# A decoder layer whose feed forward gets PSUM columns of its own, fp32 quantised rows and a written-out order of calls

## What was changed

The feed forward's transposes write fp32 into bank 6, a half tile at a time, and its down product uses columns 256 to 511 of bank 7. DVE no longer writes the quantised rows as bf16: they stay fp32 with the rounding constant `MAGIC` still added, and ACT subtracts it as it copies the transposed rows out of PSUM (`take`). The gain of the first two products moves from POOL to DVE and is taken from the row before the normalisation; the root mean square comes out of the layernorm's variance, with one wider `pow`, so `square_x` and `rms_x` go. All 16 copies `xturned` are on ACT (before: the first 6 on DVE). The loop over steps is replaced by a list of calls for each engine.

```diff
-                          ("xg", 2 * E), ("xq", 2 * E), ("xqt", 4 * R), ("hq", F), ("hqt", 4 * R), ("yout", 2 * E)])
+                          ("xg", 4 * E), ("xqt", 4 * R), ("hqt", 4 * R), ("yout", 2 * E)])
         junk = D["junk"][0:R, :]
         th = D["th"][0:R, :].rearrange("p (a n) -> p a n", a=2)
         hg = D["hg"][0:R, :].rearrange("p (a h n) -> p a h n", a=2, h=2)
         hraw = D["hraw"][0:R, :].rearrange("p (a n) -> p a n", a=2)
-        xg = D["xg"][0:R, :].rearrange("p (g e) -> p g e", g=2)
-        xq = D["xq"][0:R, :].bitcast(BF16).rearrange("p (a g e) -> p a g e", a=2, g=2)
+        xg = D["xg"][0:R, :].rearrange("p (a g e) -> p a g e", a=2, g=2)
         xqt = D["xqt"].bitcast(BF16).rearrange("p (a g c s) -> p a g c s", a=2, g=2, c=EC)
...
-            def context_out(t):
-
-                pe.wait_ge(s_xo, 2 * t + 2)
-                if t >= 1:
-                    pe.wait_ge(s_xres, t)
-                for p in range(XP):
+            def context_out(t, half):
+
+                if half == 0:
+                    pe.wait_ge(s_xo, 2 * t + 2)
+                for p in range(4 * half, 4 * half + 4):
                     last = mm(bank[7][0:R, 0:E], ctxt[:, p, t * R:(t + 1) * R], wvo[:, p, :], start=(p == 0), stop=(p == XP - 1))
-                last.then_inc(s_xy, 1)
-
+                if half:
+                    last.then_inc(s_xy, 1)
 
             def turn_x(t):
 
-                pe.wait_ge(s_xq, t + 1)
-                if t >= 1:
-                    pe.wait_ge(s_xqt, t)
-                ob = bank[6][:, :].bitcast(BF16)
                 for g in range(2):
+                    pe.wait_ge(s_xq, 2 * t + g + 1)
                     for c in range(EC):
                         i = g * EC + c
-                        last = turn(ob[:, i * R:(i + 1) * R], xq[:, t % 2, g, c * P:(c + 1) * P], identb[0:R, 0:R])
+                        last = turn(bank[6][:, i * R:(i + 1) * R], xg[:, t % 2, g, c * P:(c + 1) * P], ident[0:R, 0:R])
                 last.then_inc(s_xqp, 1)
 
-            def up(t, hf):
-
-                k = 2 * t + hf
-                if hf == 0:
-                    pe.wait_ge(s_xqt, t + 1)
+            def up(k, taken):
+
+                t, hf = k // 2, k % 2
+                pe.wait_ge(s_take, taken)
                 if k == 0:
+                    pe.wait_ge(s_qi, 2 * XP)
+                    pe.wait_ge(s_qn, XP)
                     pe.wait_ge(s_wrnd, 4)
-                if hf == 0 and k >= 2:
-                    pe.wait_ge(s_h, max(2, k - 1))
-                elif hf == 1 and k != 3:
-                    pe.wait_ge(s_h, max(1, k - 1))
                 for g in range(2):
                     for c in range(EC):
                         last = mm(bank[up_banks(k)[g]][0:R, :], xqt[:, t % 2, g, c, :], wt[g][:, c, hf * 512:(hf + 1) * 512], start=(c == 0), stop=(c == EC - 1))
                 last.then_inc(s_uv, 1)
 
-            def turn_h(t):
-
-                pe.wait_ge(s_hq, 2 * t + 1)
-                if t >= 1:
-                    pe.wait_ge(s_hqt, t)
-                ob = bank[2][:, :].bitcast(BF16)
-                for k in range(8):
-                    if k == 4:
-                        pe.wait_ge(s_hq, 2 * t + 2)
-                    last = turn(ob[:, k * R:(k + 1) * R], hq[:, t % 2, k * P:(k + 1) * P], identb[0:R, 0:R])
+            def turn_h(k):
+
+                t, hf = k // 2, k % 2
+                pe.wait_ge(s_hq, k + 1)
+                for i in range(4):
+                    last = turn(bank[6][:, i * R:(i + 1) * R], hg[:, t % 2, hf, i * P:(i + 1) * P], ident[0:R, 0:R])
                 last.then_inc(s_hqp, 1)
 
-            def down(t):
-
-                pe.wait_ge(s_hqt, t + 1)
-                if t >= 1:
-                    pe.wait_ge(s_r3, t)
-                else:
+            def down(t, *taken):
+
+                if t == 0:
                     pe.wait_ge(s_wrnd, 6)
                 for k in range(8):
-                    last = mm(bank[0][0:R, 0:E], hqt[:, k, :], wt[2][:, k, :], start=(k == 0), stop=(k == 7))
+                    if k % 4 == 0:
+                        pe.wait_ge(s_take, taken[k // 4])
+                    last = mm(bank[7][0:R, E:2 * E], hqt[:, k, :], wt[2][:, k, :], start=(k == 0), stop=(k == 7))
                 last.then_inc(s_y3, 1)
...
-                for k in range(STEPS):
-                    if k < KS:
-                        xscores(k)
-                    if 0 <= k - 2 < KS:
-                        xturn(k - 2)
-                    for i in late_queries(k):
-                        query(i)
-                    if 0 <= k - 3 < KS:
-                        xvalues(k - 3)
-                    for t in tile(k, PE_OUT):
-                        context_out(t)
-                    for t in tile(k, PE_DOWN):
-                        if t == 0:
-                            pe.wait_ge(s_xpt, KS)
-                        down(t)
-                    for t in tile(k, PE_TURN_H):
-                        if t == 0:
-                            pe.wait_ge(s_xo, B)
-                        turn_h(t)
-                    for t in tile(k, PE_TURN_X):
-                        turn_x(t)
-                    for t in tile(k, PE_UP0):
-                        up(t, 0)
-                    for t in tile(k, PE_UP1):
-                        if t == 1:
-                            pe.wait_ge(s_xexp, KS)
-                        up(t, 1)
+                xscores(0)
+                query(12)
+                xscores(1)
+                query(13)
+                xscores(2)
+                query(14)
+                xturn(0)
...
+                xvalues(15)
+                pe.wait_ge(s_xres, 3)
+                context_out(3, 0)
+                context_out(3, 1)
+                pe.wait_ge(s_take, 2)
+                turn_x(2)
+                pe.wait_ge(s_take, 3)
+                turn_h(0)
+                pe.wait_ge(s_h, 4)
+                up(4, 3)
+                pe.wait_ge(s_xexp, KS)
+                up(5, 3)
+                pe.wait_ge(s_take, 4)
+                turn_x(3)
+                pe.wait_ge(s_h, 5)
+                up(6, 5)
+                pe.wait_ge(s_take, 5)
+                turn_h(1)
+                pe.wait_ge(s_h, 6)
+                up(7, 5)
+                pe.wait_ge(s_take, 6)
+                turn_h(2)
+                pe.wait_ge(s_xres, 4)
+                down(0, 4, 6)
+                pe.wait_ge(s_take, 7)
+                turn_h(3)
+                pe.wait_ge(s_r3, 1)
+                down(1, 7, 8)
+                pe.wait_ge(s_take, 8)
+                turn_h(4)
+                pe.wait_ge(s_take, 9)
+                turn_h(5)
+                pe.wait_ge(s_r3, 2)
+                down(2, 9, 10)
+                pe.wait_ge(s_take, 10)
+                turn_h(6)
+                pe.wait_ge(s_take, 11)
+                turn_h(7)
+                pe.wait_ge(s_r3, 3)
+                down(3, 11, 12)
...
+            def take(dst, src):
+
+                nc.scalar.activation(dst, src, ACT.Copy, bias=-MAGIC).then_inc(s_take, 1)
 
             def take_x(t):
                 act.wait_ge(s_xqp, t + 1)
                 if t >= 2:
                     act.wait_ge(s_uv, 2 * (t - 1))
-                copy(xqt[:, t % 2, :, :, :].rearrange("p g c s -> p (g c s)"), bank[6][:, :].bitcast(BF16)[:, 0:4 * R]).then_inc(s_xqt, 1)
+                take(xqt[:, t % 2, :, :, :].rearrange("p g c s -> p (g c s)"), bank[6][:, 0:4 * R])
...
-            def take_h(t):
-                act.wait_ge(s_hqp, t + 1)
+            def take_h(k):
+                t, hf = k // 2, k % 2
                 if t >= 1:
                     act.wait_ge(s_y3, t)
-                copy(hqt[:, :, :].rearrange("p k s -> p (k s)"), bank[2][:, :].bitcast(BF16)[:, 0:8 * R]).then_inc(s_hqt, 1)
+                act.wait_ge(s_hqp, k + 1)
+                take(hqt[:, 4 * hf:4 * hf + 4, :].rearrange("p k s -> p (k s)"), bank[6][:, 0:4 * R])
...
+                def xturned(k):
+                    act.wait_ge(s_xptp, k + 1)
+                    if k >= 2:
+                        act.wait_ge(s_xop, k - 1)
+                    copy(xpt[:, k % 2, :, :].rearrange("p h k -> p (h k)"), bank[0][:, 0:4 * R]).then_inc(s_xpt, 1)
...
             def add2(t):
                 v.wait_ge(s_xy, t + 1)
+                if t >= 2:
+                    v.wait_ge(s_x2, t - 1)
                 nc.vector.tensor_tensor(res[:, t % 2, :], bank[7][0:R, 0:E], x1[:, t, :], ALU.add).then_inc(s_xres, 1)
+
+            def stats2(t):
                 v.wait_ge(s_xres, t + 1)
                 row_stats(1, t, res[:, t % 2, :])
 
-            def norm2(t):
-                normal(1, t, res[:, t % 2, :], x2[:, t, :], s_ln)
-
-
-            def scale_x(t):
-                f = fs[:, t, :]
-                v.wait_ge(s_gx, t + 1)
-                nc.vector.tensor_reduce(f[:, 2:4], xg[:, :, :], AXX, ALU.max, apply_absolute_value=True).then_inc(s_xg, 1)
+            def gain_x(t):
```

(298 more changed lines are left out.)

299 lines of the change are left out of this document (163 added, 136 removed).

## What the kernel has to compute

```python
x = layernorm(x + self_attention(x))                       # 16 heads of 16
x = layernorm(x + cross_attention(x, ctx, seg))            # 16 heads, a window of 128 keys in this kernel's main branch
x = layernorm(x + ffn(x))

def _act_quant(x):
    scale = 127.0 / jnp.clip(jnp.max(jnp.abs(x), axis=-1, keepdims=True), 0.0001, None)
    return jnp.clip(jnp.round(x * scale), -128, 127) / scale
def _linear_bit(x, w, g):
    return _act_quant(_rmsnorm(x, g)) @ _ternary_quant(w).T
def ffn(x):                                                # w1, w2: 1024 x 256, w3: 256 x 1024
    return _linear_bit(jax.nn.silu(_linear_bit(x, w1, g1)) * _linear_bit(x, w2, g2), w3, g3)
```

## The kernel as it stood

| what | value |
|---|---|
| time, median of 3 (range) | 192.99 us (191.11 to 193.55) |
| the profiled execution: its own time, its span | 194.26 us, 192.4 us |
| busy: PE, DVE, ACT, POOL | 144.3 us (75%), 121.6 (63%), 94.8 (49%), 75.5 (39%) |
| chain that ended last: PE, DVE, issue, ACT, POOL | 43%, 19%, 16%, 11%, 7% of the span |
| mean granted PE clock over the whole span | 0.89 of full speed |

### Its profile

How to read it: one execution, slowest core, us unless ns; L and a number is a source line. 1 busy time by engine, 2 the same in 40 slices (tenths; PEclk the granted TensorE clock), 3 DMA queues, 4 the chain that set the end, 5 groups by cost and what they waited for, 6 DMA issues and landing times.

```text
span 192.4 us, 2894 instructions
## 1 busy us (share of the span) xinstructions
PE 144.3 (75%) x967; PEld 100.7 (52%) x967; DVE 121.6 (63%) x297; ACT 94.8 (49%) x266; POOL 75.5 (39%) x85
## 2 busy tenths in 40 slices
PE   6999979997998799999569999979708850064050
PEld 1446955555786578778347667647306630061040
DVE  3055463866499656999711465657899689908822
ACT  0236633656492359699664492975641143024110
POOL 6203921392124605565322380576381067103401
PEclk9999999999999999999958999999985896558555
DMA  5999999900000000000000000000000000000001
GB/s 166 383 346 279 409 244 400 309 18 5 2 0 0 3 0 0 0 3 0 2 0 0 2 3 2 0 0 0 0 0 3 0 24 24 2 5 24 0 3 29
DMA packets 5408, 12.94 MB, mean 67 GB/s; under 512 B 1661, under 2 KB 3294, under 8 KB 4750
## 3 DMA queue, kind: packets, MB, share of 16 engines
q1 hardware_dynamic: 5102, 12.19, 19.4%
q10 hardware_dynamic: 288, 0.52, 0.9%
HBM read 12.25 MB, written 0.46 MB: 66 GB/s over the span
## 4 chain that ended last, share of the span: by engine, by line
PE 43%; DVE 19%; issue 16%; ACT 11%; POOL 7%; DMA 2%; SPq 0%; POOLq 0%; DVEq 0%; ACTq 0%
PE banks L522 9%; PE banks L595 5%; PE banks L473 5%; PE banks L311 4%; PE banks L374 3%; ACT lower L854 3%; PE banks L612 3%; ACT big L688 2%; PE banks L422 2%; PE banks L383 2%; DMA lower<-in_wqk 2%; PE banks L593 2%; ACT w_t L721 2%; PE banks L441 2%; POOL big L1351 2%
## 5 line engine op out<-in xcount | busy, mean ns | idle before, releaser
L1396 POOL TENSOR_TENSOR lower<-lower,xrec 112x512 f32<-112x512 f32 x16 | 17.4, 1087 | 34.9 <-DVE xrec L1174 34.9
L688 ACT ACTIVATE lower<-banks 128x448 f32<-128x448 f32 (+2 forms) x31 | 15.1, 490 | 22.1 <-PE banks L311 11.3
L854 ACT ACTIVATE lower<-banks,xmax 112x128 f32<-112x128 f32 x64 | 22.6, 370 | 6.5 <-DVE xmax L1168 6.5
L1331 POOL TENSOR_TENSOR rstd<-veps,mhalf 112x1 f32<-112x1 f32 x12 | 6.8, 567 | 44.1 <-DVE veps L940 43.8
L311 PE MATMUL banks<-identb,stage 112*128 112x112 bf16 x48 | 4.6, 261 | 24.9 <-DVE stage L1149 24.9
L1168 DVE TENSOR_REDUCE xmax<-banks 112x4 f32<-112x512 f32 x16 | 11.0, 687 | 17.5 <-PE banks L595 17.2
L595 PE MATMUL banks<-ka,big 128*112 128x128 f32 x128 | 19.0, 293 | 0.0
L595 PEld LDWEIGHTS banks<-ka,big 128*112 128x112 f32 x128 | 15.6, 184 | 3.8 <-issue 3.8
L311 PEld LDWEIGHTS banks<-identb,stage 112*128 112x128 bf16 x48 | 3.7, 121 | 26.6 <-DVE stage L1149 19.6
L311 PE MATMUL banks<-cst,lower 112*128 112x112 f32 (+1 forms) x104 | 15.5, 274 | 2.6 <-POOL lower L1396 2.6
L688 ACT ACTIVATE stage<-banks 128x448 bf16<-128x448 bf16 (+1 forms) x8 | 5.6, 729 | 23.7 <-PE banks L311 23.7
(11 more groups left out here) (153 smaller groups left out, 326.6 us busy)
## 6 DMA issues: line engine op xcount, KB each, us to landing
stage<-in_w_o SPq DMA_DIRECT2D x1, 2048.0 KB, 13.2
stage<-in_w SPq DMA_DIRECT2D x2, 1024.0 KB, 17.0
stage<-in_w_ukuv SPq DMA_DIRECT2D x2, 512.0 KB, 7.9
kv_t<-in_kv_win SPq DMA_DIRECT2D x1, 1024.0 KB, 8.6
kv_n<-in_w SPq DMA_DIRECT2D x1, 1024.0 KB, 21.6
stage<-in_w_uq SPq DMA_DIRECT2D x1, 768.0 KB, 6.6
lower<-in_x_t ACTq DMA_DIRECT2D x2, 256.0 KB, 3.6
lower<-in_wqk SPq DMA_DIRECT2D x2, 256.0 KB, 4.2
```

What stands on the lines that cost most here:

```text
L688: return nc.scalar.activation(dst, src, ACT.Copy, scale=scale)
L854: last = nc.scalar.activation(xprob[:, k % 3, i, :], bank[4 + k % 2][0:R, i * WIN:(i + 1) * WIN], ACT.Exp, bias=xmax[:, k % 3, i:i + 1], a ...
L1396: g.tensor_tensor(xprob[:, (k - 1) % 3, :, :], xprob[:, (k - 1) % 3, :, :], xrec[:, (k - 1) % 3, :].unsqueeze(2).broadcast_to([R, 4, WIN]) ...
```

## A guess before measuring

TensorE and cross-attention round trips bound it to 145 us, then a chain of short single-tile steps with no engine full. 193 - 1 - 8 + 1 = 185, with the POOL step gone 184 us; 8 times in 10 between 175 and 194.

## On the chip

Run time went down by 12.3%.

The changed kernel takes 168.66 us (median of 4, 168.42 to 169.06), the kernel before beside it 192.36 us: a ratio of 0.877, 95% interval 0.871 to 0.884, or 23.7 us less. A kernel's measured time is here the median of all its executions; a ratio to the kernel before leaves out the one or two executions of some kernels that were over 1.5% above that kernel's fastest.

A forecast was written before the change was run, and what follows sets the result against it.

The forecast's parts named there:

- up to 145 us the kernel is held by TensorE and the cross-attention's round trips: Everything ahead of the last projection: TensorE and round trips set the time; no gain was counted there.
- half of the 16.5 us of VectorE's idle time behind 145 us: From 145 us to the end: VectorE idles 16.5 us, and 8 us of it goes through the new order.
- less work on VectorE: In the tail: passes removed against a product of about 0.7 us per tile added, net perhaps 1 us less.
- the POOL step: In the last tiles' path: a POOL step of 1267 ns per tile goes, taking the forecast from 185 to 184.
- The calling of the last two tiles side by side: Behind the last projection: one of the order changes given for the 8 us of idle time gone.
- The freed banks: In the tail: nothing of the feed forward waits for banks 0 and 2, part of the 8 us.
- the two stretches of 8.39 and 7.60 us: In the chain of waits after the last projection: stretches in which the last tiles were said only to wait.
- the second pass: VectorE's second quantisation pass, eight of 420 ns for hidden rows and the like for inputs, leaves the path.
- The six copies moved to ScalarE: Between 67.7 and 93 us, where ScalarE is busy 19.7 of 25.3 us: a cost of 1 us allowed.
- The way to the other side: Last projection some 8 us later behind second tile's hidden rows, tail only 6 shorter: 195 us; slower given 0.10.

The follow-up runs named there:

- the old front with the new tail: New data path in the loop order of the kernel before up to step 18, then the changed kernel's list: 185.08 us, 0.962 of the kernel before.

## Afterwards

### Why the prediction was wrong

**The main cause.** The time fell by 23.7 us, from 192.36 to 168.66, because of the order in which each engine's list has its calls. With the new data path of the feed forward called in the old order, the kernel took 194.3 us, no gain at all. With the new order only ahead of the last projection (the output projection of the last tile) it took 181.3, only behind it 185.1, with both 168.7. Counted from the start of the cross-attention loop, ahead of which nothing was changed, the traces of these four take 126.1, 113.2, 115.3 and 102.1 us, so the two parts, some 13 and 11 us, add up. Busy times over the whole kernel hardly moved (VectorE 121.6 to 119.5 us, TensorE 144.3 to 142.6): the order turned idle time into overlapped work. The fp32 rows have a part in it only in that order: with bf16 rows put back in the new order it took 176.1 us, so 16.3 us of the gain stay without them and 7.4 hang on them.

**The step that failed: "up to 145 us the kernel is held by TensorE and the cross-attention's round trips".** From this the prediction took no gain ahead of the last projection. That stretch, from the start of the cross-attention loop to the end of the last projection, fell from 83.8 to 71.4 us, half of the whole gain. The trace of before held the hint: from 93 to 122 us VectorE was busy 12.4 of 29 us, with waits of 4.7 and 5.6 us for the next scores, and TensorE itself was idle about 4 us there and 7.6 of the 23 us from 122 to 145, 6.2 of them in one wait. No engine was full there either. The new list projects the first tile 10 us earlier (counted from the loop's start, its end moves from 38.8 to 28.7 us) and calls the first tiles' feed forward among the steps of the cross-attention; VectorE is then busy 25.5 of the 29 us from 93 to 122. Counted from the loop's start the last projection begins 12.1 us earlier, at 66.0 in place of 78.1. The last scores account for 6.4 of that (they begin at 52.7 in place of 59.1), and 5.7 lie between them and the projection. With these 12.4 us of the stretch taken off as well, the predicted 184 us would have been 171.6.

**The tail: near in size, for one of its reasons.** The prediction put down half of the 16.5 us of VectorE's idle time behind 145 us as gone, 8 us, and took 1 us each for less work on VectorE and for the POOL step: 10 us. Measured from the end of the last projection, this tail fell by 10.2 us, from 40.9 to 30.7, and VectorE's idle time in it from 15.8 to 6.4. The half was put down without a reason for its size, so that it came out so near is luck. The calling of the last two tiles side by side is the reason that the runs bear out: tile by tile, the same kernel had a tail of 43.5 us in place of 30.7. The freed banks are not, as far as bank 0 goes: with the down product put back in bank 0 and the new order behind the last projection, the tail was 30.8 us. And the two stretches of 8.39 and 7.60 us in the chain of waits, in which the prediction had the last tiles only wait, were not idle: VectorE was busy 3.6 us in each and TensorE 4.7 and 2.9, one short step after the other.

**The POOL step and the second pass "gone from the path".** In the old order their going was worth nothing (194.3 us). In the new order the kernel with VectorE's second pass and bf16 transposes put back took 176.1 us, 7.4 more, and the pass took 7.0 us of VectorE's time. The prediction counted such steps as if they were independent of the order.

**The six copies moved to ScalarE, 1 us of cost allowed.** With these copies back on VectorE the kernel took 170.1 us, not clearly different from 168.7. No cost of the move showed.

**The way to the other side**, a later last projection behind the second tile's hidden rows, did not come about: the last projection began earlier, as said, and not later.

**What stays open.** Which single moved call carries most of the 13 us ahead of the last projection was not isolated, nor whether it is the feed forward called earlier or the new order of the cross-attention's own calls. The old data path as a whole was not run in the new order; only the bf16 rows were put back. Beyond that only the engine of the six copies is ruled out, and one moved call in the kernel before (the last projection one step earlier, 193.2 us) is shown to bring nothing alone.

### What to carry to other kernels

Where busy times leave slack on every engine, read the idle time of each engine stretch by stretch, over the whole span and not just near the end: waits of 4 to 6 us on a second engine under a stage that looks bound elsewhere were room here for the next stage's first tiles. The order was changed here on all engines together; in the one case where a call was moved on one engine alone, it met the next list's order (193.2 us). And what cheaper steps are worth hung on the order: the same shorter data path was worth nothing in one order (194.3 us), and the bf16 rows cost 7.4 us in the other. Last, compare traces from a common point behind whatever the change does not touch: 2.6 us of the 25.2 between the two traces here lay ahead of the loop.

### What the runs showed of the hardware

**A VectorE pass held by a POOL operation.** With the bf16 rows put back in the new order, two of the eight passes of 512 columns that write them took 1.38 us in place of 0.43. Both began while POOL was in a product, and ended 0.28 us after it did (POOL's timeline first, then VectorE's):

```profile
124.44 1.45 POOL L1606 TENSOR_TENSOR stage<-stage,g_b 112x512 f32<-112x512 f32 x1
127.57 1.45 POOL L1606 TENSOR_TENSOR stage<-stage,g_b 112x512 f32<-112x512 f32 x1 [1.68 <-DVE stage L1270]
```

```profile
124.79 1.38 DVE L1304 TENSOR_SCALAR stage<-stage 112x512 bf16<-112x512 f32 x1
...
127.92 1.38 DVE L1304 TENSOR_SCALAR stage<-stage 112x512 bf16<-112x512 f32 x1
```

The Trainium skill, page "SBUF — State Buffer", section "Who interferes with whom", says that VectorE and GpSimd share one pair of SBUF ports, that some VectorE forms, tensor_scalar among them, can need it, and that whichever issues first keeps the other fully out for the whole instruction. This trace agrees, with 1.38 us beside 0.43; as a pass of 0.43 us ended 0.28 us after POOL did, it shows the wait but not that no part of the pass came before. The changed kernel has such a case in fp32: a pass of 0.89 us in place of 0.48, from 122.69 us, that also ended 0.28 us after POOL's.

**The first matmuls.** The first 16 fp32 matmuls of the kernel, the same call on the same data, took 8.9 us in the profile of before and 6.3 in that of the changed kernel (groups by line, the first 20 us):

```profile
L374 PE MATMUL banks<-lower 128*128 128x448 f32 x16 | 8.9, 725 | 0.6 <-DMA lower<-in_wqk 0.6
```

```profile
L371 PE MATMUL banks<-lower 128*128 128x448 f32 x16 | 6.3, 549 | 0.5 <-DMA lower<-in_wqk 0.5
```

The column for the granted clock is 1.00 in both stretches, but the rows of the weight loads that go with these matmuls show two speeds. In the profile of before they start 0.75 us apart and take 0.34 us each up to the one at 9.57 us, and from 10.27 us on they start 0.38 us apart and take 0.19. In that of the changed kernel they start 0.38 us apart from 5.40 us on. Four rows of before around that moment:

```profile
8.82 0.34 PEld L374 LDWEIGHTS banks<-lower 128*128 128x128 f32 x1 [0.41 <-issue]
9.57 0.34 PEld L374 LDWEIGHTS banks<-lower 128*128 128x128 f32 x1 [0.41 <-issue]
10.27 0.19 PEld L374 LDWEIGHTS banks<-lower 128*128 128x128 f32 x1 [0.37 <-issue]
10.65 0.19 PEld L374 LDWEIGHTS banks<-lower 128*128 128x128 f32 x1 [0.18 <-issue]
```

The spacing halves at one moment, and the factor is that between the two levels of TensorE's clock, 1.2 and 2.4 GHz. That the clock is the cause is not shown, as its column stays at 1.00. The moment does not go with the change: the old front with the new tail had these matmuls at 9.1 us and the six copies back on VectorE at 8.6, the new data path in the old order at 6.4, and the kernel before with one projection moved at 7.0. The loop starts at 67.4 to 67.9 us in the long cases, at 65.7 in the one between and at 65.0 to 65.2 in the short ones. This is the 2.6 us by which the two traces differ ahead of the loop, and it is why the front and the tail are measured from the loop's start. What decides the moment no run shows.
